# Row scaling on ScalarE with a GpSimd bias, and four waits in other places

**Profiler page.** How to read it: one execution, slowest core, us unless ns; L and a number is a source line. 1 busy time by engine, 2 the same in 40 slices (tenths; PEclk the granted TensorE clock), 3 DMA queues, 4 the chain that set the end, 5 groups by cost and what they waited for, 6 DMA issues and landing times.

```text
span 1539.0 us, 18091 instructions
## 1 busy us (share of the span) xinstructions
PE 1409.1 (92%) x6912; PEld 1003.0 (65%) x6912; DVE 698.6 (45%) x1311; ACT 373.1 (24%) x671; POOL 397.3 (26%) x419
## 2 busy tenths in 40 slices
PE   6989999999999999999985778786999999999997
PEld 4668888888888888887763667665544444444444
DVE  3457776765435225145357877774411111111127
ACT  3323333334322212212322322221211111111110
POOL 1001111112215215225323332332312222222216
PEclk9999999999989999999997899998999999999999
DMA  8942223434311001001114031327599999999998
GB/s 243 351 146 69 86 73 95 120 102 123 89 61 55 1 28 56 0 28 46 51 55 171 20 110 37 114 97 270 215 354 395 398 392 396 397 398 399 397 395 312
DMA packets 113205, 274.90 MB, mean 179 GB/s; under 512 B 19552, under 2 KB 36960, under 8 KB 113120
## 3 DMA queue, kind: packets, MB, share of 16 engines
q1 hardware_dynamic: 92784, 232.05, 40.8%
q10 hardware_dynamic: 13456, 25.43, 4.4%
q0 software_dynamic: 6880, 16.26, 4.2%
HBM read 232.02 MB, written 41.68 MB: 178 GB/s over the span
## 4 chain that ended last, share of the span: by engine, by line
PE 68%; DVE 14%; issue 4%; POOL 3%; ACT 2%; DMA 2%; DVEq 0%; ACTq 0%; POOLq 0%
PE sc L1283 10%; PE tb L116 6%; PE tb L118 6%; PE tb L117 6%; PE acc L116 5%; PE acc L118 5%; PE acc L117 5%; PE acc L1307 5%; PE acc L1261 5%; PE sc L118 2%; PE sc L117 2%; PE sc L116 2%; PE acc L1257 2%; DVE a_probs L1634 1%; DVE a_mx L1630 1%
## 5 line engine op out<-in xcount | busy, mean ns | idle before, releaser
L938 POOL TENSOR_TENSOR f_h_lo<-f_h,f_h_hi 128x512 fp32r<-128x512 f32 x64 | 83.1, 1298 | 308.3 <-ACT f_h_hi L1529 308.3
L1885 DVE TENSOR_TENSOR e_h<-e_sg,sc 128x384 f32<-128x384 f32 x32 | 17.7, 554 | 236.3 <-PE sc L1283 236.3
L1792 DVE TENSOR_TENSOR f_h<-f_relu 128x512 f32<-128x512 f32 x64 | 53.5, 836 | 134.6 <-ACT f_relu L1525 129.3
L116 PE MATMUL tb<-f_xt_hi,up_hi 128*128 128x512 f32 x256 | 104.3, 407 | 2.2 <-DVE a_kbd L1823 2.2
L118 PE MATMUL tb<-f_xt_lo,up_hi 128*128 128x512 f32 x256 | 102.4, 400 | 0.0
L117 PE MATMUL tb<-f_xt_hi,up_lo 128*128 128x512 f32 x256 | 102.3, 400 | 0.0
L116 PE MATMUL acc<-dn_hi,f_h_hi 128*128 128x512 f32 x256 | 100.0, 391 | 0.5 <-POOL f_h_lo L938 0.5
L118 PE MATMUL acc<-dn_lo,f_h_hi 128*128 128x512 f32 x256 | 99.7, 389 | 0.0
L117 PE MATMUL acc<-dn_hi,f_h_lo 128*128 128x512 f32 x256 | 99.6, 389 | 0.0
L111 POOL TENSOR_TENSOR e_carriers<-ident 1x1 f32<-1x1 f32 x62 | 23.2, 374 | 288.8 <-ACT e_y L1602 284.7
L1307 PE MATMUL acc<-e_wd,e_ht 128*64 128x512 f32 x384 | 89.5, 601 | 8.1 <-DVE e_ht L1888 8.1
(11 more groups left out here) (273 smaller groups left out, 3340.1 us busy)
## 6 DMA issues: line engine op xcount, KB each, us to landing
e_wd<-in_L_ffn_w_down SPq DMA_DIRECT2D x64, 768.0 KB, 18.7
e_wg<-in_L_ffn_w_gate SPq DMA_DIRECT2D x64, 768.0 KB, 17.7
e_wu<-in_L_ffn_w_up SPq DMA_DIRECT2D x64, 768.0 KB, 20.1
v_d<-f_v ACTq DMA_DIRECT2D x16, 512.0 KB, 4.9
z_v_raw<-v_d SPq DMA_DIRECT2D x64, 128.0 KB, 2.7
o_part<-sums_d SPq DMA_DIRECT2D x16, 512.0 KB, 10.1
sums_d<-zero_row ACTq DMA_DIRECT2D x1, 4352.0 KB, 15.4
f_wq<-in_L_xattn_Wq SPq DMA_DIRECT2D x16, 256.0 KB, 4.5
```

Source lines behind the costliest of these rows:

```text
L116: pe.matmul(out, l_hi, r_hi, start=first, stop=False)
L938: pool.tensor_tensor(h_lo[:, c % 2, :], h_f[:, :], h_hi[:, c % 2, :].bitcast(F32), ALU.subtract)\
L1792: dve.tensor_tensor(h_f[:, :], relu[:, :], relu[:, :], ALU.mult).then_inc(h_done, 1)
```

**Timings so far.**

| what | before |
|---|---|
| median of 3 runs | 1551.02 us (1548.22 to 1551.25) |
| the profiled execution, its time and span | 1540.8 us, span 1539.0 us |
| busy in the span: PE, DVE, ACT, POOL | 1409.1, 698.6, 373.1, 397.3 us |
| mean granted TensorE clock | 0.965 of full speed |

**Task.**

```python
x = x + L0_xattn(layernorm(x), ctx)     # 16 heads, rope on the context
x = x + L0_ffn(layernorm(x))            # 512 -> 2048 -> 512, relu^2, gate, layernorm
x = x + L1_xattn(layernorm(x), ctx)     # 16 heads of 32, causal: the stage changed here
x = x + L1_ffn(layernorm(x))            # 64 experts, top 4, 64 slots each, and a shared one

def layernorm(x, eps=1e-5):
    m, v = mean(x), var(x)              # over a row of 512
    return (x - m) / sqrt(v + eps)

# the router of the last part: top 4 of 64 logits, softmax over the four, a table by expert
# of (token, weight) with 64 slots; scatter-add of weighted expert outputs; plus silu(x@a)*(x@b)@c
```

**Change tried.** The rows of two norms, `a_mom` (ahead of the second attention) and `r_mom` (ahead of the router), are scaled by ScalarE as scale times row plus bias; GpSimd makes the bias (minus mean times reciprocal deviation) in two more small operations. `r_scale` stands at the end of its step in the plan, where it stood at the start. `r_stats` stands ahead of the choice in the routing units. The addition of the slot table, which VectorE did in unit `rt`, is a unit `tab` of its own in the next step, behind `s`; its bank is freed by a semaphore of its own. ScalarE's wait for the zero rows stands at the third chunk of the first batch's values (`o`, 0, 2), where it stood at the first. Two semaphores are folded into others.

```diff
 class Moments:
+    def rstd_shift(self, pool, n, scaled):
+        if n >= 2:
+            pool.wait_ge(scaled, (n - 1) * self.tiles)
+        pool.wait_ge(self.mv_done, (n + 1) * self.tiles)
+        pool.tensor_tensor(self.ve[:, :], self.mv[:, n % 2, :, 1], self.eps, ALU.add).then_inc(self.ve_done, 1)
+        pool.wait_ge(self.ve_done, n + 1)
+        pool.tensor_tensor(self.rs[:, n % 2, :], self.ve[:, :], self.half_neg, ALU.pow).then_inc(self.rs_done, 1)
+        pool.wait_ge(self.rs_done, 3 * n + 1)
+        pool.tensor_tensor(self.shift[:, n % 2, :], self.mv[:, n % 2, :, 0], self.rs[:, n % 2, :], ALU.mult)            .then_inc(self.rs_done, 1)
+        pool.wait_ge(self.rs_done, 3 * n + 2)
+        pool.tensor_scalar(self.shift[:, n % 2, :], self.shift[:, n % 2, :], -1.0, None, ALU.mult).then_inc(self.rs_done, 1)
+
+    def scale_act(self, act, n, tile, out, source):
+        act.wait_ge(self.rs_done, 3 * n + 3)
+        return act.activation(out, source, ACT.Identity, bias=self.shift[:, n % 2, tile:tile + 1],
+                              scale=self.rs[:, n % 2, tile:tile + 1])
...
     def step(t):
         out = []
-        n = t - M - 2
-        if n >= 0 and n % M < ST:
-            out.append(("r_scale", n // M, n % M))
         if t + 2 < STEPS:
             out.append(("s", *divmod(t + 2, M)))
+        n = t - M - 6
+        if n >= 0 and n % M < ST and n % HALF == 1:
+            out.append(("tab", n // M, n % M // HALF))
...
         if t + 2 < STEPS:
             out.append(("soft", *divmod(t + 2, M)))
+        n = t - M - 2
+        if n >= 0 and n % M < ST:
+            out.append(("r_scale", n // M, n % M))
...
     def routing(g):
-        for lag, kinds in ((5, ("rt",)), (4, ("r_exp", "rc", "r_w")), (3, ("rl",)), (2, ("rx",)), (1, ("r_stats",))):
+        for lag, kinds in ((1, ("r_stats",)), (5, ("rt",)), (4, ("r_exp", "rc", "r_w")), (3, ("rl",)), (2, ("rx",))):
...
# ScalarE
-                    if u == ("o", 0, 0):
+                    if u == ("o", 0, 2):
                         act.wait_ge(zero_stored, 16)
...
+                elif kind == "a_scale":
+                    a_mom.scale_act(act, u[1], u[2], a_xl[:, u[2], :], a_xl[:, u[2], :]).then_inc(a_xn, 1)
+                elif kind == "r_scale":
+                    n = u[1] * ST + u[2]
+                    if n >= 2:
+                        act.wait_ge(t_full, full(("rx", (n - 2) // ST, (n - 2) % ST)))
+                        act.wait_ge(xn_stored[n % 2], n // 2 * 16)
+                    r_mom.scale_act(act, n, 0, rn[:, n % 2, :], a_xr[:, u[2], :]).then_inc(rn_done, 1)
...
# VectorE
-                elif kind == "a_scale":
-                    a_mom.scale(dve, u[1], u[2], a_xl[:, u[2], :], a_xl[:, u[2], :]).then_inc(a_xn, 1)
...
-                elif kind == "rt":
+                elif kind == "tab":
                     tabulate(u)
```

More of the change, by code:

```diff
@@ L313, with __init__ @@
 class Moments:
-    def __init__(self, semaphores, tag, tiles, small, row_consts, ident):
+    def __init__(self, semaphores, tag, tiles, small, row_consts, ident, shift_place=None):
+        self.shift = shift_place(tag + "_shift", [P, 2, tiles]) if shift_place else None
         self.tiles, self.ident = tiles, ident
@@ L329, in stats @@
             carry_wait(dve, self.ident, self.carrier[:, :]).then_inc(self.bn_done, 1)
+            if self.shift is not None and n >= 2:
+                dve.wait_ge(self.rs_done, 3 * (n - 1))
             for t in range(self.tiles):
@@ L484, in main_plan @@
              ("r_scale", LAST, 3), ("rx", LAST, 3), ("r_exp", LAST, 0), ("rc", LAST, 0), ("r_w", LAST, 0), ("unit", 1),
-             ("rl", LAST, 1), ("rt", LAST, 0), ("unit", 2), ("r_exp", LAST, 1), ("rc", LAST, 1),
-             ("r_w", LAST, 1), ("unit", 3), ("rt", LAST, 1), ("slots",), ("unit", 4), ("unit", 5), ("xg", 0)]
+             ("rl", LAST, 1), ("rt", LAST, 0), ("tab", LAST, 0), ("unit", 2), ("r_exp", LAST, 1), ("rc", LAST, 1),
+             ("r_w", LAST, 1), ("unit", 3), ("rt", LAST, 1), ("tab", LAST, 1), ("slots",), ("unit", 4), ("unit", 5), ("xg", 0)]
     unit = 6
@@ L672, in main_block @@
         y_mom = Moments(semaphores, "f_y", ST, small, row_consts, ident)
-        a_mom = Moments(semaphores, "a_x", ST, beside_stage, row_consts, ident)
-        r_mom = Moments(semaphores, "r_x", 1, small, row_consts, ident)
+        a_mom = Moments(semaphores, "a_x", ST, beside_stage, row_consts, ident, small)
+        r_mom = Moments(semaphores, "r_x", 1, small, row_consts, ident, small)
         (t_full, t_hi, t_act, t_dve, f_xl_ld, f_w_hi, f_w_lo, f_xn, h_done, h_hi_done, h_lo_done, gate_full, top_read,
@@ L709, in main_block @@
         v20_ld = part_ld[0:PR]
-        out_stored, wo_hi_done, wo_lo_done = semaphores("o_stored", "a_wo_hi_done", "a_wo_lo_done")
-        ACT_FREES, DVE_FREES = ("up", "rx"), ("x0", "q0", "p0", "fx", "kv", "vv", "x", "q", "p", "o", "rc", "rt")
+        out_stored, tabbed = semaphores("o_stored", "r_tabbed")
+        ACT_FREES, DVE_FREES = ("up", "rx"), ("x0", "q0", "p0", "fx", "kv", "vv", "x", "q", "p", "o", "rc")
         SPLIT = ("x0", "q0", "p0", "fx", "x", "q", "p", "o")
@@ L716, in main_block @@
         for u in plan:
-            if u[0] in ACT_FREES + DVE_FREES + ("rl",):
+            if u[0] in ACT_FREES + DVE_FREES + ("rl", "rt"):
                 TURNS[u] = len(TURNS)
@@ L720, in main_block @@
                     FREED[u] = (idx_done, (2 * u[1] + u[2] + 1) * HALF)
+                elif u[0] == "rt":
+                    FREED[u] = (tabbed, 2 * u[1] + u[2] + 1)
                 elif u[0] in ACT_FREES:
@@ L978, in _ @@
                 elif kind == "a_stats" and u[2] == ST - 1:
-                    a_mom.rstd(pool, u[1])
+                    a_mom.rstd_shift(pool, u[1], a_xn)
                 elif kind == "r_stats":
-                    r_mom.rstd(pool, u[1] * ST + u[2])
+                    r_mom.rstd_shift(pool, u[1] * ST + u[2], rn_done)
                 elif kind == "f_aff":
@@ L1186, in project @@
                 if b == 0:
-                    pe.wait_ge(wo_lo_done, KT)
+                    pe.wait_ge(wq_lo_done, 2 * KT)
                     pe.wait_ge(sum_done, LAST * ST + st + 1)
@@ L1514, in _ @@
                     act.wait_ge(wo_ld, 16)
-                    act.copy(wo_hi[:, k, :], wo_raw[:, k, :]).then_inc(wo_hi_done, 1)
+                    act.copy(wo_hi[:, k, :], wo_raw[:, k, :]).then_inc(wq_hi_done, 1)
                 elif kind == "up":
@@ L1700, in tabulate @@
                 n = 2 * u[1] + u[2]
+                u = ("rt",) + u[1:]
                 dve.wait_ge(t_full, full(u))
@@ L1703, in tabulate @@
                 if n == 0:
-                    dve.tensor_copy(tabs[:, :, :], got).then_inc(t_dve, 1)
+                    dve.tensor_copy(tabs[:, :, :], got).then_inc(tabbed, 1)
                 else:
                     dve.wait_ge(*FREED[("rt", (n - 1) // 2, (n - 1) % 2)])
-                    dve.tensor_tensor(tabs[:, :, :], tabs[:, :, :], got, ALU.add).then_inc(t_dve, 1)
+                    dve.tensor_tensor(tabs[:, :, :], tabs[:, :, :], got, ALU.add).then_inc(tabbed, 1)
             def make_slots():
@@ L1833, in _ @@
                     k = u[1]
-                    dve.wait_ge(wo_hi_done, k + 1)
+                    dve.wait_ge(wq_hi_done, KT + k + 1)
                     dve.tensor_tensor(wo_lo[:, k, :], wo_raw[:, k, :], wo_hi[:, k, :].bitcast(F32),
-                                      ALU.subtract).then_inc(wo_lo_done, 1)
+                                      ALU.subtract).then_inc(wq_lo_done, 1)
                 elif kind == "s":
@@ L1850, in _ @@
                 elif kind == "r_scale":
[L1851 to L1856, removed]
+                    if u[1:] == (0, 0):
                         dve.memset(seen[:, 0, :], 0.0).then_inc(seen_done, 1)
```

**Estimate beforehand.** The prediction took the second attention to hang on VectorE's order of work, its relief capped by TensorE's idle time. It summed 13.8 + 26 - 2 = 38 us, so 1551 - 38 = 1513 us, range 1499 to 1531.

**After the run.** The kernel now needs 1.1% less time.

| what | before | changed |
|---|---|---|
| median of four runs | 1549.87 us (1548.22 to 1551.25) | 1531.96 us (1530.52 to 1533.33) |
| ratio to before | | 0.989, 95% interval 0.9871 to 0.9909 |
| profiled execution, time and span | 1540.8, 1539.0 us | 1530.52, 1528.7 us |
| busy: PE, DVE, ACT, POOL | 1409.1, 698.6, 373.1, 397.3 us | 1417.0, 678.5, 395.9, 406.1 us |

The kernel is 17.9 us faster, not 37 to 38. The profiled execution of the kernel before took 9 us less than its timed runs, that of the changed kernel about as much as its own. So the difference of the two spans, 10.3 us, isn't the gain, and the stages are compared one by one instead.

What follows compares the result with a forecast made beforehand.

Steps and rivals of the forecast that it cites:

- ScalarE's wait of 13.8 us for the zero rows goes whole: Second attention: ScalarE's stall for the zero rows, with the other engines behind it, was counted as a 13.8 us gain.
- The deferred table gives back 8 us of VectorE's 16 us of waiting: Second attention: deferring the addition a step returns half of VectorE's 16.0 us wait for the table's products, 8 us.
- The scaling and its wait, 19.4 + 8.8 + 6 us of VectorE's order: Second attention: VectorE loses its 19.4 us deviation wait, 8.8 us of router scalings and 6 us of attention scalings.
- the order of the statistics is no term of its own: Routing units: statistics ahead of the choice shorten the same wait as the scaling's move, so nothing extra was counted.
- TensorE cannot give more than it idles: Second attention: TensorE's idle time, 22 us plus at most as much around it, cuts VectorE's 42 us to 26 us.
- 2 us come back in the tail: Tail's serial chain: two more GpSimd operations and a ScalarE pass in a few places cost 2 us.
- The way to a slower kernel: ScalarE's waits delay the exponential: Second attention: in-order ScalarE waits delay it 2.5 us in each of 16 steps, ending near 1555 us; slower 0.06.

**Why the kernel got 17.9 us faster and not 38.**

The main cause of the miss: the deferred addition of the table, counted as a gain of up to 8 us, costs 9 to 11 us. With it deferred alone the kernel took 1557.5 us against 1548.4 (9.1 us slower), and with it put back right behind its products the changed kernel took 1521.0 us in place of 1532.0. The gain that is left comes from the zero rows' wait, the order of the statistics and, less surely, the scaling. With the wait for the zero rows moved alone the kernel took 1538.9 us against 1549.7 (10.9 us faster); with the statistics moved alone 1540.6 against 1548.4 (7.8 us faster). With VectorE scaling again, all else as changed, it took 1537.5 us, 5.6 us more than the changed kernel by the medians and 4 us by the ratios, whose intervals overlap. The parts add up to 10.9 + 7.8 + 5.6 - 9.1 = 15.2 us; the whole is 17.9, and each part is uncertain by some 2 to 4 us.

Point by point:

- *ScalarE's wait of 13.8 us for the zero rows goes whole.* Right in kind; it gave 10.9 us. In the trace VectorE, on which the steps hang, stood only 9.82 us of ScalarE's 13.84, as it still had a residual and a centring (the row maximum and its subtraction) to do. The term was taken from the wait of an engine that others hang on, not from theirs.
- *The deferred table gives back 8 us of VectorE's 16 us of waiting.* This is the step that failed, and the larger part of the miss. With the addition put back, the changed kernel is 28.8 us under the kernel before; the prediction without this term comes to 30 us, if its 8 us are taken off the 26 us whole (it counted only 26 of 42, so its share may be less). The wait itself went nearly as forecast: with the deferral alone, VectorE's wait for the table's products within the steps fell from 7.4 us to nothing, and the wait for the logits, which TensorE makes behind these products, rose from 3.0 to 4.6 us. But this was more than outweighed, as the prediction left out that the addition also frees a bank. In the changed kernel TensorE stood for it four times, 8.3 us in all, three times of these ahead of the transposes of probabilities. Behind one of these gaps its products ran at half the clock (a start every 0.43 us in place of 0.23, at a granted clock of 0.54), so one step took 10.30 us in place of 5.97. What TensorE makes then comes late: with the deferral alone, VectorE waits 14.8 us more for scores and for high halves of queries and probabilities. (With the addition put back, the trace has none of TensorE's waits for it.)
- *The scaling and its wait, 19.4 + 8.8 + 6 us of VectorE's order, are the larger part of 26 us; the order of the statistics is no term of its own.* The owners were wrong: moving the statistics alone took the wait from 19.4 to 11.2 us and brought 7.8 us, while the move of the scaling to ScalarE brought about 4 to 6 us, timed with the addition deferred. The size was nearer: with the addition put back, the gain beside the zero rows' 10.9 us is 17.9 us, where the prediction has 26 - 8 - 2 = 16 us for it, if the table's 8 us are taken off whole.
- *TensorE cannot give more than it idles.* Right in places: TensorE was busy 28.0 of 30 us in a stretch of four steps after the change. It can't be all of why the scaling gave little, as over all the steps TensorE still idled 43 of 231 us (62 of 252 before). Where TensorE has no queries of a next batch to make, in the last batch, a plain step fell by 1.6 us, from 6.11 to 4.50 us.
- *2 us come back in the tail.* From the last row maximum to the first gathered expert rows the changed kernel took 76.6 us and two variants that also scale on ScalarE 75.5 and 76.8 us; four kernels that scale on VectorE took 70.6 to 74.1 us. So the scaling on ScalarE costs about that or more. One cause is read in the chain of the changed kernel (start, us, what):

```profile
1066.94 4.67 PE acc L1287 x8
...
1072.13 0.81 ACT r_n L357
```

The last scaling now stands behind ScalarE's part of the first shared unit, which waits for its 4.67 us of products; on VectorE it didn't. That this is the whole cost was not tried. The tail of the kernel before's profiled execution was shorter (68.9 us) than in any other trace, and its granted clock there was 0.91, where the others had 0.83 to 0.89.

- *The way to a slower kernel: ScalarE's waits delay the exponential.* It didn't happen: ScalarE's scaling of the router rows waited twice, 9.3 and 2.2 us, both times in the tail. With the scaling ahead of the exponential the kernel took 1529.4 us, not told apart from 1532.0. (The sum of this step is off as well: 2.5 us in each of 16 steps is 40 us, which ends at 1553 us and not near 1555.)

What stays open is how much the scaling would be worth without the deferred addition, as it was timed only with it; why it brought only 4 to 6 us; and whether the deferred addition would pay with a bank of its own, which was not tried.

**What to carry to other kernels.**

A wait is worth removing only if what the engine needs next is ready sooner. Here VectorE's wait for the table did go, 7.4 us in the steps, but what it needs next comes from TensorE, which now stood for the bank: the wait came back under other names, and longer. An operation that reads an accumulation bank also frees it: before such a read is deferred, find which work comes next on that bank, and count its wait and the lower clock behind the gap against the gain. And where two edits shorten the same wait, time the cheaper one alone: one line of order took 8 of 19 us.

**What the runs showed of the hardware that was not expected.**

A scaling of 128x512 with a bias and a scale per row takes 802 to 810 ns on ScalarE, where VectorE took 540 to 547 ns for its form (medians by tile). The Trainium skill, "ScalarE: Activation LUTs", section "What ACT_TABLE_LOAD costs", gives 186 ns plus 0.833 ns per element of a row and about 93 ns for each operand that is a pointer per row. An estimate by that page of the Trainium skill for two such operands is 186 + 427 + 186 = 799 ns, and this case's trace agrees with its 802 to 810.

TensorE's clock did not follow a gap of one length alike. Behind a wait of 2.53 us for the bank, most of the twelve products of a query projection started 0.43 us apart; behind one of 2.54 us, 60 us earlier, they kept to 0.23 us. The four kernels that defer the addition have eight such gaps within the steps, of 2.53 to 2.55 us; this one alone was followed by products that all kept the full clock. In the slow case the products ran from 983.23 to the start of the last at 987.42, 4.19 us, where 2.63 us (977.35 to 979.98) was the time without a gap: 2.5 us of the 4.3 us lost there is the wait, and 1.6 us lie in the products, most of which ran at the lower clock.
